# Experts in 71 steps of 256 slots, with expert and weights chosen on the chip, in place of 40 blocks of 512 slots

**Profile.** The page is one execution under the profiler, slowest core; times in us unless marked ns, Lnnn a source line. Parts: engine busy times, 40 slices in busy tenths (PEclk is TensorE's granted clock), DMA queues, the critical chain, the costliest instruction groups (busy, mean ns, idle before and its releaser), DMA issues.

```text
span 2327.8 us, 43007 instructions
## 1 busy us (share of the span) xinstructions
PE 2184.6 (94%) x14976; PEld 1807.3 (78%) x14976; DVE 1247.3 (54%) x3029; ACT 975.2 (42%) x1882; POOL 765.7 (33%) x706
## 2 busy tenths in 40 slices
PE   4799999999999983999999999999999999999997
PEld 4566777677777762888888888888888888888886
DVE  6777878888888872344344344343443433443342
ACT  1355555655655652333333333333333333333331
POOL 4233333333333322232322322332333333233232
PEclk9899999999999996999999999999999999999998
DMA  2466676677666653113113122112112112121110
GB/s 68 128 122 133 125 132 134 126 126 134 132 129 134 134 134 76 23 30 78 27 28 80 33 28 73 28 27 74 28 26 71 28 26 71 28 28 20 28 27 9
DMA packets 148416, 168.07 MB, mean 72 GB/s; under 512 B 30194, under 2 KB 127228, under 8 KB 147776
## 3 DMA queue, kind: packets, MB, share of 16 engines
q1 hardware_dynamic: 112144, 132.25, 26.8%
q0 software_dynamic: 36144, 34.09, 9.5%
HBM read 118.99 MB, written 63.21 MB: 78 GB/s over the span
## 4 chain that ended last, share of the span: by engine, by line
PE 73%; DMA 8%; DVE 5%; issue 5%; SPq 4%; POOL 2%; ACT 2%; DVEq 0%; POOLq 0%; ACTq 0%
PE bank L1231 18%; PE bank L1233 18%; PE bank L1232 18%; PE bank L1238 5%; PE bank L1299 4%; DMA kst<-parts_rows 4%; PE bank L1270 3%; PE bank L1287 2%; SPq L406 2%; PE bank L1408 2%; DVE mx L902 2%; POOL out_x L594 1%; SPq L415 1%; DMA out_x<-ye,tab 1%; PE bank L1226 1%
## 5 line engine op out<-in xcount | busy, mean ns | idle before, releaser
L1164 DVE TENSOR_TENSOR hid<-sg,bank 128x512 f32<-128x512 f32 x320 | 220.2, 688 | 757.4 <-ACT sg L767 757.4
L1231 PE MATMUL bank<-xeT_hi,w_lo 128*128 128x512 f32 x1280 | 500.4, 391 | 4.7 <-issue 3.3
L1233 PE MATMUL bank<-xeT_hi,w_hi 128*128 128x512 f32 x1280 | 502.0, 392 | 0.0
L1232 PE MATMUL bank<-xeT_lo,w_hi 128*128 128x512 f32 x1280 | 501.7, 392 | 0.0
L594 POOL DMA_INDIRECT out_x<-ye,tab x160 | 252.1, 1576 | 719.4 <-ACT ye L780 615.3
L767 ACT ACTIVATE sg<-bank 128x512 f32<-128x512 f32 x320 | 191.5, 598 | 551.2 <-PE bank L1233 551.2
L670 ACT ACTIVATE probs<-bank 128x512 f32<-128x512 f32 x512 | 297.9, 604 | 223.0 <-PE bank L1287 220.7
L902 DVE TENSOR_REDUCE mx<-bank 128x2 f32<-128x512 f32 x512 | 343.5, 688 | 65.3 <-PE bank L1270 50.3
L1231 PE MATMUL bank<-w_hi,hid_lo 128*128 128x256 f32 x1280 | 362.7, 283 | 0.2 <-DVE hid_lo L1154 0.2
L1232 PE MATMUL bank<-w_lo,hid_hi 128*128 128x256 f32 x1280 | 359.2, 281 | 0.0
L1233 PE MATMUL bank<-w_hi,hid_hi 128*128 128x256 f32 x1280 | 359.2, 281 | 0.0
(11 more groups left out here) (158 smaller groups left out, 2928.7 us busy)
## 6 DMA issues: line engine op xcount, KB each, us to landing
kst<-parts_rows SPq DMA_DIRECT2D x384, 64.0 KB, 2.6
w_raw<-in_L_ffn_W SPq DMA_DIRECT2D x24, 1024.0 KB, 7.2
parts_rows<-qparts SPq DMA_DIRECT2D x32, 384.0 KB, 4.7
parts_rows<-kparts SPq DMA_DIRECT2D x32, 384.0 KB, 3.9
qst<-parts_rows SPq DMA_DIRECT2D x64, 192.0 KB, 3.0
x_tok<-in_x SPq DMA_DIRECT2D x32, 256.0 KB, 7.4
qst<-parts_rows SPq DMA_DIRECT2D x64, 128.0 KB, 3.1
out_x<-in_x SPq DMA_DIRECT2D x32, 256.0 KB, 7.6
```

What stands on the lines that cost most here:

```text
L1164: dve.tensor_tensor(hid[f % 2][:, :], sg[f % 2][:, :], banks[4 + f % 2][:, :], ALU.mult)\
L1231: pe.matmul(dst, st_lo, mv_hi, start=start, stop=False)
L1232: pe.matmul(dst, st_hi, mv_lo, start=False, stop=False)
L1233: return pe.matmul(dst, st_hi, mv_hi, start=False, stop=stop)
```

**Timings so far.**

| what | us |
|---|---|
| time, median of 3 runs (lowest to highest) | 2333.29 (2331.46 to 2333.44) |
| span of the profiled execution | 2327.8 |
| first transpose of the expert stage starts | 932.21 |
| ScalarE weighs the last block's result | 2311.79 |
| TensorE (PE) busy | 2184.6 (94%) |
| VectorE (DVE) busy | 1247.3 (54%) |
| ScalarE (ACT) busy | 975.2 (42%) |
| GpSimd (POOL) busy | 765.7 (33%) |

**Reference program.**

```
xf = attention(x, cond).reshape(8192, 256)
top_v, top_i = top_k(xf @ Wr, 2)                    # 8 experts
top_p = softmax(top_v)
experts, weights = top_i.reshape(16384), top_p.reshape(16384)
pos = place of each entry within its expert, in order of the tokens
kept = pos < 2560
xe[experts, pos] = xf[tokens]                       # (8, 2560, 256), zero where empty
h  = silu(xe @ W1) * (xe @ W3)                      # W1, W3: (8, 256, 1024)
ye = h @ W2                                         # W2: (8, 1024, 256)
out = x;  out[tokens] += kept * weights * ye[experts, pos]
```

**Change tried.** The expert stage becomes 71 steps of 256 slots. The number 71 is the most that 16384 entries can need: 64 full steps and one partly filled one for each expert but one. VectorE works out from the final counts which expert and which group of slots each step has (`plan`); steps that are left over get an empty group. In every step GpSimd fetches the slot table, the tokens and all three weight matrices by index (`fetch_table`, `fetch_tokens`, `fetch_weights`), so the weights are fetched and split in all six pieces in every step, also when the expert is the same as before. The raw weights have two buffers in place of one. Rows of a weight matrix are dealt to partitions so that each partition's part lies together in DRAM, which makes the split of W1 and W3 read with a step of eight elements. `up` fills a bank with two pieces of 256 slots in place of one piece of 512; adds of a step are issued a step later. The lines that fall away stand in the functions above.

```diff
 C = D // P
 FC = F // P
-BLK = 512
+BLK = 256
 JT = BLK // P
-NBLK = CAP // BLK
+EBLK = CAP // BLK
+STEPS = T * TOPK // BLK + NE - 1
+UNROLL = 4
...
+        slot_groups = slots.rearrange("(n j) w -> n (j w)", j=JT)
+        w_rows = [w.rearrange("e (p k) n -> (e p) (k n)", p=P) for w in (w1, w3, w2)]
         parts_rows = nc.dram_tensor("parts_rows", [2, 2, C, 3, P, S], BF16, kind="Internal").ap()
...
+        def split_piece(dst, n):
+            if n < 4:
+                return dst[:, n // 2, (n % 2) * F:(n % 2 + 1) * F].rearrange("p (k j) -> p k j", k=FC)
+            return dst[:, 2, (n % 2) * F:(n % 2 + 1) * F]
+        def raw_piece(raw, n):
+            if n < 4:
+                return raw[:, n // 2, (n % 2) * F:(n % 2 + 1) * F].rearrange("p (j k) -> p k j", k=FC)
+            return raw[:, 2, (n % 2) * F:(n % 2 + 1) * F]
+        def loads_before(s, p):
...
+        def steps_of(eng, step):
+            groups = STEPS // UNROLL
+            for s in range(UNROLL):
+                step(Count(s), s)
+            with eng.Fori(1, groups) as i:
+                for j in range(UNROLL):
+                    step(Count(j, UNROLL, i), j)
+            for s in range(groups * UNROLL, STEPS):
+                step(Count(s), s % UNROLL)
         def has(s, ahead_by):
...
+            def load_first_expert():
+                for n in range(3):
+                    sp.dma_start(w_raw[0][:, n, :], w_rows[n][0:P, :]).then_inc(w_first_in, 16)
...
+            def pick_group(s, j):
+                met = ahead(pool, s * 16)
                 pool.wait_ge(const_ready, CONSTANTS)
                 pool.wait_ge(tab_in, met)
...
+                pool.tensor_copy(group_now[j % 2][:, :], group_row[:, bass.ds(s.value, 1)]).then_inc(group_picked, 1)
+            def fetch_table(s, j):
+                met = ahead(pool, s)
+                added = ahead(pool, (s - 3) * (JT * 16))
+                pool.wait_ge(const_ready, CONSTANTS)
+                pool.wait_ge(group_picked, met)
+                if not (s.i is None and s.first < 4):
+                    pool.wait_ge(adds_out, added)
+                pool.indirect_dma_start(
+                    out=tab[j % UNROLL][:, :, :].rearrange("p j w -> p (j w)"), out_offset=None, in_=slot_groups,
+                    in_offset=bass.IndirectOffsetOnAxis(ap=group_now[j % 2][:, 0:1], axis=0),
+                    bounds_check=TABLE_ROWS // JT - 1, oob_is_err=False).then_inc(tab_in, 16)
+            def fetch_tokens(s, j):
+                b = j % 2
+                met = ahead(pool, s * 16 + 16)
+                pool.wait_ge(const_ready, CONSTANTS)
+                pool.wait_ge(tab_in, met)
+                for t in range(JT):
                     pool.indirect_dma_start(
...
+                        out=xe[b][:, t, :], out_offset=None, in_=y_rows,
+                        in_offset=bass.IndirectOffsetOnAxis(ap=tab[j % UNROLL][:, t, 0:1].bitcast(U32), axis=0),
                         bounds_check=T - 1, oob_is_err=False).then_inc(xe_in[b], 16)
...
+            def pick_weight(s, j):
+                met = ahead(pool, loads_before(s, j % 2) * 48)
+                pool.wait_ge(const_ready, CONSTANTS)
+                pool.wait_ge(w_raw_in[j % 2], met)
+                pool.tensor_copy(weight_now[j % 2][:, :], weight_row[:, bass.ds(s.value, 1)])\
+                    .then_inc(weight_picked, 1)
+            def fetch_weights(s, j):
+                b = j % 2
+                met = ahead(pool, s)
+                split = ahead(pool, (s - 1) * PIECES)
+                pool.wait_ge(const_ready, CONSTANTS)
+                pool.wait_ge(weight_picked, met)
+                if not (s.i is None and s.first < 2):
+                    pool.wait_ge(w_lo_ready, split)
+                for n in range(3):
+                    pool.indirect_dma_start(
+                        out=w_raw[b][:, n, :], out_offset=None, in_=w_rows[n],
+                        in_offset=bass.IndirectOffsetOnAxis(ap=weight_now[b][:, 0:1], axis=0),
+                        bounds_check=NE * P - 1, oob_is_err=False).then_inc(w_raw_in[b], 16)
+            def add(s, j):
+                met = ahead(pool, s + 1)
+                added = ahead(pool, s * (JT * 16))
                 pool.wait_ge(const_ready, CONSTANTS)
                 pool.wait_ge(ye_act, met)
...
+                pool.wait_ge(ye_dve, met)
+                if not (s.i is None and s.first == 0):
+                    pool.wait_ge(adds_out, added)
+                for t in range(JT):
                     pool.indirect_dma_start(
...
+                        out=out_rows,
+                        out_offset=bass.IndirectOffsetOnAxis(ap=tab[j % UNROLL][:, t, 0:1].bitcast(U32), axis=0),
+                        in_=ye[j % 2][:, t, :], in_offset=None, bounds_check=T - 1, oob_is_err=False,
                         compute_op=ALU.add).then_inc(adds_out, 16)
...
+                pool.dma_start(tab[0][:, :, :].rearrange("p j w -> p (j w)"), slot_groups[0:P, :]).then_inc(tab_in, 16)
...
+                fetch_tokens(Count(0), 0)
+                pool.wait_ge(rows_planned, 2)
+                pick_weight(Count(1), 1)
+                fetch_weights(Count(1), 1)
+                pick_group(Count(1), 1)
+                fetch_table(Count(1), 1)
+                def step(s, j):
+                    if exists(s, 1):
+                        if not (s.i is None and s.first == 0):
+                            pool.wait_ge(xeT_filled, s.value)
+                        fetch_tokens(s + 1, j + 1)
+                    if exists(s, 2):
+                        pick_weight(s + 2, j + 2)
+                        fetch_weights(s + 2, j + 2)
+                    if exists(s, -1):
+                        add(s - 1, j - 1)
+                    if exists(s, 2):
+                        pick_group(s + 2, j + 2)
+                        fetch_table(s + 2, j + 2)
+                steps_of(pool, step)
+                add(Count(STEPS - 1), STEPS - 1)
             slots_of(pool, pro, slot, last)
...
+            def split_high(s, j, n):
+                b = j % 2
+                if s.i is None and s.first == 0:
+                    act.wait_ge(w_first_in, 48)
+                else:
+                    act.wait_ge(w_raw_in[b], (loads_before(s, b) * 48 + 48).value)
+                if n == 0 and not (s.i is None and s.first < 2):
+                    act.wait_ge(down_filled, ((s - 1) * JT).value)
+                act.activation(split_piece(w_hi[b], n), raw_piece(w_raw[b], n), ACT.Copy).then_inc(w_hi_ready, 1)
+            def take_high(s, j):
+                if not (s.i is None and s.first == 0):
+                    act.wait_ge(up_filled, (s * PAIRS).value)
+                act.wait_ge(xeT_filled, (s + 1).value)
+                act.activation(xeT_hi[:, :, :], gen3[j % 2], ACT.Copy).then_inc(xeT_hi_ready, 1)
+            def hidden_high(s, f):
+                act.wait_ge(h_ready, (s * PAIRS + (f + 1)).value)
+                act.activation(hid_hi[:, 2 * f:2 * f + 2, :], hid[f % 2][:, :, :], ACT.Copy).then_inc(h_hi_ready, 1)
+            def gate(s, f):
+                act.wait_ge(gate_filled, (s * PAIRS + (f + 1)).value)
+                act.activation(sg[f % 2][:, :, :], banks[2 + f % 2][:, :].rearrange("p (f n) -> p f n", f=2), ACT.Silu)\
+                    .then_inc(sg_ready, 1)
+            def weigh_out(s, j):
+                act.wait_ge(down_filled, (s * JT + 2).value)
+                if not (s.i is None and s.first < 2):
+                    act.wait_ge(adds_out, ((s - 1) * (JT * 16)).value)
+                act.activation(ye[j % 2][:, 1, :], o_ps[1][:, 0:D], ACT.Copy,
+                               scale=tab[j % UNROLL][:, 1, 1:2].bitcast(F32)).then_inc(ye_act, 1)
...
+            def last():
+                take_high(Count(0), 0)
+                def step(s, j):
+                    more = exists(s, 1)
+                    for f in range(PAIRS):
+                        gate(s, f)
                         if f >= 1:
...
+            def split_low(s, j, n):
+                b = j % 2
+                dve.wait_ge(w_hi_ready, (s * PIECES + (n + 1)).value)
+                dve.tensor_tensor(split_piece(w_lo[b], n), raw_piece(w_raw[b], n), split_piece(w_hi[b], n),
+                                  ALU.subtract).then_inc(w_lo_ready, 1)
+            def take_low(s, j):
+                dve.wait_ge(xeT_hi_ready, (s + 1).value)
+                dve.tensor_tensor(xeT_lo[:, :, :], gen3[j % 2], xeT_hi[:, :, :], ALU.subtract)\
+                    .then_inc(xeT_lo_ready, 1)
+            def hidden(s, f):
+                dve.wait_ge(sg_ready, (s * PAIRS + (f + 1)).value)
+                dve.wait_ge(up_filled, (s * PAIRS + (f + 1)).value)
+                if f >= 2:
+                    dve.wait_ge(h_lo_ready, (s * PAIRS + (f - 1)).value)
+                dve.tensor_tensor(hid[f % 2][:, :, :], sg[f % 2][:, :, :],
```

(181 more changed lines are left out.)

160 lines of the change are left out of this document (39 added, 121 removed).

**Forecast.** TensorE was taken to bound the expert stage: 71 steps of 19.0 us make 1348 us against 1380 before, and 2333 - 1380 + 1348 + 1 = 2302 us. It predicted 2300 us, from 2215 to 2400.

**Outcome.** New time over old: 1.115, so slower.

The changed kernel takes 2595.29 us (median of four runs, 2586.90 to 2607.56), against 2332.38 us before (now four runs, 2326.04 to 2333.44). The ratio is 1.115, 95% interval 1.112 to 1.117. The forecast was 2300 us, with a range from 2215 to 2400 us.

What follows compares the result with a forecast made beforehand.

Steps and rivals of the forecast that it cites:

- the term for VectorE's work between the last `up` matmul of a step and the first of the next: Expert stage, end of each step: hid, low-part and weight passes, 4 x 0.69 + 4 x 1.22 = 7.6 us, delay the next `up`.
- 6.1 us of work on TensorE: Expert stage, end of each step: transposes and `down`, 0.4 + 48 x 0.118 us, are all TensorE has to fill VectorE's 7.6 us.
- one of two things that could make the kernel slower: Weight splits with a step of eight, or GpSimd's queue serving loads singly: 20.5 us a step, kernel 2410 us; slower 0.33.
- the sum: Whole kernel: 2333 - 1380 + 1348 + 1 = 2302 us, with the expert stage at 19.0 us a step.
- A 256-column matmul costs half a 512-column one: Expert stage, TensorE: matmuls start 0.12 us apart at 256 columns, 0.23 at 512, so halving costs almost nothing per column.
- 17.4 us were forecast: TensorE's work in one expert step, never kept waiting: 144 x 0.118 = 17.0 us of matmuls plus four transposes.
- 19.0 us a step forecast: Expert stage: a step with TensorE's work and some 1.6 us lost waiting for VectorE; the stage takes 1348 us.
- 17.4 + 1.6 us: One expert step: 17.4 us of TensorE work plus some 1.6 us lost where VectorE's 7.6 us exceeds TensorE's 6.1.
- The other thing that the prediction feared: Expert stage, GpSimd's queue: 3 MB of weights a step served one after the other, 20.5 us a step, kernel 2410 us.

**Why the prediction was wrong.**

**The main cause is the strided read in the weight split.** The change reads W1 and W3 with a step of eight fp32 elements, and four of the six passes in each step took 2.1 us on both engines, where they took 1.06 us on ScalarE and 1.22 us on VectorE before. With these passes reading plain and all else kept, the kernel took 2283.35 us in place of 2595.29 us, and a step 19.04 us in place of 23.20 us. That is 1.5% less than the kernel before took on the same chip (2318.96 us, one run each).

**The step of the prediction that failed** is the term for VectorE's work between the last `up` matmul of a step and the first of the next: 4 x 0.69 + 4 x 1.22 = 7.6 us. The next `up` waits for the end of this work. The 1.22 us had been measured on a plain read, and were carried over to passes that the change itself makes strided. With 2.1 us for the two of the four pieces that are strided it is 9.4 us, against 6.1 us of work on TensorE. The prediction named the strided read as one of two things that could make the kernel slower, but left it out of the sum, and priced it at 20.5 us a step and 2410 us. The price that the traces show is 2.1 us against 1.06 or 1.22 us for 1024 elements in each partition, at 32 bytes from one to the next and at 16 bytes alike. The Trainium skill (SBUF — State Buffer, section Door 1) says that an access that crosses to a new 16-byte line pays a penalty; the trace agrees.

**That price was too low as well.** With 9.4 us in the sum a step takes 17.4 + 3.3 = 20.7 us, and 23.20 were measured. Against the run with plain reads a step grew by 4.16 us: 2.40 us are waits for tokens, of which there were none, 0.94 us are longer waits for VectorE's low parts (1.89 in place of 0.95 us), and the remaining 0.8 us are TensorE's own work, 18.9 us in place of 18.1, at a granted clock of 0.95 in place of 1.00. The sum had neither the waits for tokens nor the clock.

Two engines cause the waits. The first is VectorE with its own queue. With the step of eight kept, but the weight loads issued by the sync engine in place of GpSimd, a step took 22.20 us and the kernel 2520.76: TensorE waited 2.61 us a step for the hidden layer's low part and 0.62 us for the weights' low part, 3.23 us together, where 9.4 us against 6.1 gives 3.3. The other 19.0 us of the step were TensorE's own work, at a granted clock of 0.96. With the sync engine's loads and plain reads the kernel took 2290.77 us, so this part is 2519.0 - 2289.0 = 230 us of span.

The second is GpSimd, which the sum did not have at all. In these traces an instruction of GpSimd that begins while VectorE runs a pass with two inputs from SBUF gets on only when the pass, or a row of such passes, has ended. The clearest rows are from the run in which VectorE alone reads with the step of eight: a copy of one number in each partition that takes 0.20 us with plain reads took 2.27 us there and ended together with VectorE's pass, both at 1712.71 us, and two issues of a gather ended 0.83 to 0.84 us after a pass. In the changed kernel the issue of a weight load took 2.27 us in the mean (1.01 us with plain reads). From 1200 to 2200 us GpSimd was busy for 753.9 us, waited 105.7 us for the slot table that it fetches itself, and spent the rest between its own instructions. So its round of eight indirect DMAs took the whole 23.2 us of a step without a wait for another engine, and TensorE waited for the tokens that it fetches. The Trainium skill (SBUF — State Buffer, section SBUF: two separate sides) says that a VectorE instruction with two SBUF inputs and a GpSimd instruction that reads SBUF exclude each other: whichever starts first has the ports that they share for the whole instruction, and the other is blocked. The two ends at 1712.71 us agree.

Taking the weight loads off GpSimd saved 75 us (2594.4 - 2519.0), with an uncertainty of some 20 us, because the two were not timed together: the kernel before took 13 us less beside the second. With plain reads it made no difference who issued the weight loads (spans of 2281.4 and 2289.0 us). The 230 and 75 us hold for this order alone: in the changed kernel itself the tokens are the longer wait, and with GpSimd freed the waits for VectorE rose from 1.89 to 3.23 us a step.

**ScalarE's pass, doubled as well, adds next to nothing to VectorE's.** With the step of eight left on VectorE alone the kernel took 2582.39 us, about what it takes with the step on both. ScalarE's pass lengthened alone was not run.

**What was right.** A 256-column matmul costs half a 512-column one, 0.12 us from start to start against 0.23: with no weight work after step 1 a step took 17.67 us, where 17.4 us were forecast, and the kernel 2194.53 us. The work on weights that fits beside TensorE only in part was sized well for plain reads: 19.0 us a step forecast, 19.04 us measured, of which TensorE waits 0.60 us for the hidden layer's and 0.35 us for the weights' low part. That the two agree to 0.04 us is luck: the terms were 17.4 + 1.6 us, and measured 17.67 + 1.37. So 71 small steps gain some 125 us if nothing is done to weights, give back 19.04 - 17.67 = 1.37 us a step, or 97 us, for fetching and splitting all six pieces anew each time, and lose 313 us by the stride. The other thing that the prediction feared, that 3 MB a step on GpSimd's queue would be too much for the DMA, did not come true: the loads landed in 7.5 us in the median, and with plain reads the kernel took 2283.35 us with all of them on that queue.

**What stays open.** With a step of four elements in place of eight the passes were as long, and yet the kernel took 2492.25 us, 103 us less. GpSimd's round was again without a wait for another engine, 21.9 us in place of 23.2: the issue of a gather took 1.40 us in place of 1.86, the copy for the weight index 0.59 in place of 1.69, and the issues of weight loads and adds a little more than before. TensorE waited 0.81 us a step for tokens in place of 2.40 us. Why the gather and the copy were held up less there was not found. The size of GpSimd's part thus hangs on how its round and VectorE's passes fall against each other.

**What to carry to other kernels.**

The duration of an instruction belongs to its access pattern as well as to its shape: when a change turns a plain read into a strided one, the row of before is no price for it, and the layout that makes a DMA's rows contiguous may move the cost to every pass that reads them. Look at which engine's queue ends last at the hand-over from one step to the next, and add up that queue with the new prices; then ask which other engine is held up by it: here VectorE's longer passes, with two inputs from SBUF, also held up GpSimd's instructions, and with them the DMAs that GpSimd issues. Work that one step repeats for the sake of uniformity, here six weight pieces, is free only as far as the queue has room between two hand-overs.

**What the hardware showed that was not expected.**

The waits cost more than their own length. In the run in which VectorE alone reads with the step of eight (2582.39 us), TensorE waited 3.50 us for tokens up to 1712.21 us, and then worked without a gap at half its clock, 1.2 GHz of 2.4, before it came back. The end of the wait, and the two stretches with the columns length, busy us (and count) of PE, PEld, DVE, ACT and POOL, then the granted clock, DMA share and GB/s:

```profile
1712.21 1.11 PE L1585 MATMUL bank<-ident,xe 128*128 128x128 f32 x4 [3.50 <-DMA xe<-y_rows,tab]
...
1713.40:1718.00 4.60, 4.60 (x23) 4.60 (x23) 3.76 (x3) 3.40 (x4) 3.67 (x3) 0.50 0.54 180
1718.20:1723.00 4.80, 4.80 (x43) 4.80 (x42) 1.48 (x2) 0.81 (x2) 4.36 (x3) 1.00 0.99 362
```

Nearly the same time holds 23 matmuls in the one and 43 in the other. Over the thousand us from 1200 the granted clock was 0.90 in that run, 0.95 in the changed kernel and 1.00 with plain reads, where no wait of TensorE was longer than 0.6 us.
